# A spiking gate with a sparse feed-forward: new order in the opening, the test product behind six blocks, and another last group

### What does this kernel compute?

```python
def cond(inputs, initial_state):
    rates = relu(inputs) * 0.001
    def step(voltage, rate_t):
        for _ in range(4):
            voltage = voltage + rate_t
            spikes = floor(voltage)
            voltage = voltage - spikes
        return voltage, spikes          # the spikes of the last substep
    _, s = scan(step, initial_state, swapaxes(rates, 0, 1))
    return swapaxes(s, 0, 1) / 0.001

def ffn(h):                             # W1: 256x1024, W2: 1024x256
    return relu(h @ W1 + b1) @ W2 + b2

out = x + ffn(cond(x, cond_1024))
```

### What was edited?

- Opening: TensorE's first transposes wait for two constants in place of all, and GpSimd makes `ident` first. ScalarE makes `block_of` between the first two pairs of rates. The resting row's outer product is put ahead of, and between, the two halves of the transposes of group 1, in the order: bias product, blocks 0 to 3, first half, blocks 4 to 6, `weigh`, block 7, second half. The second half's rates of group 1 come behind the copy of the resting row.
- Groups 0 to 5: `weigh` of the next group stands behind six inner blocks in place of two. In group 6 it stands behind all eight in place of six.
- The load of the register that says whether further rounds are needed (`load_more`) stands ahead of `fill_slots`.
- Group 6: three outer blocks ahead of the last group's count in place of two; the last group is counted and transposed by parts (part 0, part 1), and there `b1` is transposed to a column once.
- Group 7: no bias products on TensorE. ScalarE adds `b1` in its Relu, block by block, and VectorE adds `b2` less the resting row as it copies the result out. `b2` is loaded once more, over all partitions.

```diff
@@ -210,6 +218,7 @@
             sp.dma_start(w1_sb[:], w1.rearrange("(k p) i -> p k i", p=P)).then_inc(w1_loaded, 16)
             load(2, 2)
             load(3, 3)
+            sp.dma_start(b2_rows[:], b2.rearrange("(a h) -> a h", a=1).to_broadcast([P, H])).then_inc(b2_spread, 16)
             for g in range(GROUPS):
                 it, k = divmod(g, RING)
                 sp.wait_ge(rested[k], it * 16 + 16)
@@ -249,11 +258,25 @@
                 pe.wait_ge(spikes_sure, g + 1)
                 if g:
                     pe.wait_ge(row_ready, g)
-                for t in range(TILES):
+                count_tiles(k, range(TILES)).then_inc(counted, 1)
+
+            def count_tiles(k, tiles):
+                for t in tiles:
                     for half in range(HK):
                         mm = nc.tensor.matmul(ps_cnt[:, t:t + 1], token_tile(k, half, t), ones[:, 0:1],
                                               start=(half == 0), stop=(half == HK - 1))
-                mm.then_inc(counted, 1)
+                return mm
+
+            def count_by_part(g, k, it):
+
+                pe.wait_ge(spikes_sure, g + 1)
+                pe.wait_ge(b1_kept, 1)
+                for q in range(PARTS):
+                    pe.wait_ge(spikes_made, g * PARTS + q + 1)
+                    mm = count_tiles(k, range(q * PTILES, (q + 1) * PTILES))
+                    if q == PARTS - 1:
+                        mm.then_inc(counted, 1)
+                    turn_spikes(g, k, it, q)
 
             def weigh(g, k, it):
 
@@ -307,11 +330,21 @@
                                           stop=(half == HK - 1 and i % HALF_I == HALF_I - 1))
                 return mm
 
-            def outer(i):
-                return nc.tensor.matmul(ps_y[:], hid[:, i], w2_sb[:, i], start=False, stop=(i == IK - 1))
+            def inner_alone(i):
+                for half in range(HK):
+                    mm = nc.tensor.matmul(ps_h[i // HALF_I][:, i % HALF_I], w1_sb[:, half, i * P:(i + 1) * P],
+                                          slot_in[:, half * SLOTS:(half + 1) * SLOTS], start=(half == 0), stop=(half == HK - 1))
+                return mm
+
+            def outer(i, first=False):
+                return nc.tensor.matmul(ps_y[:], hid[:, i], w2_sb[:, i], start=first, stop=(i == IK - 1))
 
             def outer_bias():
                 nc.tensor.matmul(ps_y[:], ones32[0:2], bias_rows[:], start=True, stop=False)
+
+            def load_more(g):
+                pe.wait_ge(place_step, g * 3 + 3)
+                return nc.tensor.value_load(extra[0:1, g % 2:g % 2 + 1], min_val=0, max_val=TILES)
 
             def further_rounds(g, n):
                 with pe.If(n):
@@ -333,42 +366,60 @@
                         mm.then_inc(x_sum, 1)
                         take(pe, x_next)
 
-            pe.wait_ge(consts_made, CONSTS)
+            pe.wait_ge(consts_made, 2)
             pe.wait_ge(cond_loaded, 16)
             for half in range(HK):
                 mm = nc.tensor.transpose(ps_cond[:, half, :], cond_sb[:, half * P:(half + 1) * P], ident[0:B, 0:B])
             mm.then_inc(cond_turned, 1)
             turn(0, 0, 0, [0])
             turn(0, 0, 0, [1])
+            pe.wait_ge(consts_made, CONSTS)
             pe.wait_ge(b1_step, 7)
             pe.wait_ge(block_step, 4)
             for n in range(2):
                 nc.tensor.matmul(ps_h[n][:].rearrange("p i s -> p (i s)"), b1_parts[:],
                                  block_of[:, n * HALF_I:(n + 1) * HALF_I].rearrange("p i s -> p (i s)"),
                                  start=True, stop=True).then_inc(rest_pre_ready, 1)
-            turn(1, 1, 0)
-            weigh(0, 0, 0)
-
             pe.wait_ge(w2_loaded, 16)
-            pe.wait_ge(rest_hid_ready, 2)
             pe.wait_ge(small_loaded, 16 * 2)
             pe.wait_ge(bias_cleared, 1)
             nc.tensor.matmul(ps_y[:], ones32[0:2], bias_rows[:], start=True, stop=False)
-            for i in range(IK):
+            pe.wait_ge(rest_hid_ready, 1)
+            for i in range(HALF_I):
+                outer(i)
+            turn(1, 1, 0, [0])
+            pe.wait_ge(rest_hid_ready, 2)
+            for i in range(HALF_I, IK):
                 mm = outer(i)
+                if i == IK - 2:
+                    weigh(0, 0, 0)
             mm.then_inc(y_ready, 1)
+            turn(1, 1, 0, [1])
             count(0, 0, 0)
             turn_spikes(0, 0, 0, 0)
             turn_spikes(0, 0, 0, 1)
             rank(0, 0, 0)
 
+            pe.wait_ge(place_step, 3)
+            more = nc.tensor.value_load(extra[0:1, 0:1], min_val=0, max_val=TILES)
             fill_slots(0, 0, 0)
             turn(2, 2, 0, [0])
             pe.wait_ge(w1_loaded, 16)
             for g in range(GROUPS):
                 it, k = divmod(g, RING)
-                pe.wait_ge(place_step, g * 3 + 3)
-                further_rounds(g, nc.tensor.value_load(extra[0:1, k % 2:k % 2 + 1], min_val=0, max_val=TILES))
+                further_rounds(g, more)
+                if g == GROUPS - 1:
+                    pe.wait_ge(slot_in_ready, g + 1)
+                    for i in range(IK):
+                        mm = inner_alone(i)
+                        if i % HALF_I == HALF_I - 1:
+                            mm.then_inc(pre_ready, 1)
+                    pe.wait_ge(y_used, g + 1)
+                    for i in range(IK):
+                        pe.wait_ge(hid_ready, g * 2 + i + 1)
+                        mm = outer(i, first=(i == 0))
+                    mm.then_inc(y_ready, 1)
+                    break
                 for n in range(2):
                     inner_bias(n)
                 pe.wait_ge(slot_in_ready, g + 1)
@@ -376,31 +427,37 @@
                     mm = inner(i, slot_in)
                     if i % HALF_I == HALF_I - 1:
                         mm.then_inc(pre_ready, 1)
-                    if i == (5 if g == GROUPS - 2 else 1):
+                    if i == (IK - 1 if g == GROUPS - 2 else 5):
                         ahead(g, 1, weigh)
                 ahead(g, 2, lambda g, k, it: turn(g, k, it, [1]))
                 pe.wait_ge(y_used, g + 1)
-                early = 2 if g == GROUPS - 2 else 0
-                if early:
+                if g == GROUPS - 2:
                     outer_bias()
-                for i in range(early):
-                    pe.wait_ge(hid_ready, g * 2 + i // HALF_I + 1)
-                    outer(i)
+                    pe.wait_ge(row_ready, g + 1)
+                    nc.tensor.transpose(ps_b1, b1_sb[:], ident[0:IK, 0:IK]).then_inc(b1_turned, 1)
+                    for i in range(IK):
+                        if i == 3:
+                            ahead(g, 1, count_by_part)
+                            ahead(g, 1, rank)
+                        if i == 5:
+                            more = load_more(g + 1)
+                            ahead(g, 1, fill_slots)
+                        pe.wait_ge(hid_ready, g * 2 + i // HALF_I + 1)
+                        mm = outer(i)
+                    mm.then_inc(y_ready, 1)
+                    continue
                 ahead(g, 1, count)
                 ahead(g, 1, lambda g, k, it: turn_spikes(g, k, it, 0))
                 ahead(g, 1, lambda g, k, it: turn_spikes(g, k, it, 1))
-                if not early:
-                    outer_bias()
-                for i in range(early, IK):
-                    if i == early + 1:
+                outer_bias()
+                for i in range(IK):
+                    if i == 1:
                         ahead(g, 1, rank)
-                    if early and i == 5:
-                        ahead(g, 1, fill_slots)
                     pe.wait_ge(hid_ready, g * 2 + i // HALF_I + 1)
                     mm = outer(i)
                 mm.then_inc(y_ready, 1)
-                if not early:
-                    ahead(g, 1, fill_slots)
+                more = load_more(g + 1)
+                ahead(g, 1, fill_slots)
                 ahead(g, 3, lambda g, k, it: turn(g, k, it, [0]))
 
         @block.scalar
@@ -485,9 +542,9 @@
             act.dma_start(b1_sb[:], b1.rearrange("(k p) -> k p", p=P)).then_inc(small_loaded, 16)
             act.dma_start(bias_rows[1:2], b2.rearrange("(a h) -> a h", a=1)).then_inc(small_loaded, 16)
             make_rates(0, 0, 0, [0])
-            make_rates(0, 0, 0, [1])
             act.wait_ge(block_step, 3)
             nc.scalar.copy(block_of[:], block_col[:].unsqueeze(2).to_broadcast([PARTS_K, IK, SLOTS])).then_inc(block_step, 1)
+            make_rates(0, 0, 0, [1])
             for n in range(2):
                 act.wait_ge(rest_pre_ready, n + 1)
                 relu(n).then_inc(rest_hid_ready, 1)
@@ -495,7 +552,6 @@
             open_full(0, 0, 0, 0)
             make_rates(1, 1, 0, [0])
             open_room(0, 0, 0, 0)
-            make_rates(1, 1, 0, [1])
             open_full(0, 0, 0, 1)
             open_room(0, 0, 0, 1)
 
@@ -503,6 +559,7 @@
             act.wait_ge(bias_cleared, 1)
```

(42 more changed lines are left out.)

### Where does the old version spend its time?

The page is one execution under the profiler, slowest core; times in us unless marked ns, Lnnn a source line. Parts: engine busy times, 40 slices in busy tenths (PEclk is TensorE's granted clock), DMA queues, the critical chain, the costliest instruction groups (busy, mean ns, idle before and its releaser), DMA issues.

```text
span 145.9 us, 2739 instructions
## 1 busy us (share of the span) xinstructions
PE 118.3 (81%) x1038; PEld 100.5 (69%) x1038; DVE 117.3 (80%) x167; ACT 100.3 (69%) x133; POOL 32.7 (22%) x48
## 2 busy tenths in 40 slices
PE   0655699586999699969987998789969989999910
PEld 0444467475978687959766977787859778879800
DVE  0499988699999999999999999999999999310000
ACT  4447991799986998599869886997599852441110
POOL 7870000330303330403050304030302040004040
PEclk9999999999999999999999999999999999999995
DMA  3999910089999999996999689999781888102002
GB/s 98 328 405 420 420 67 0 0 157 185 189 326 210 194 314 313 234 320 229 163 175 354 211 180 270 364 360 182 130 251 64 145 147 261 60 4 23 6 0 29
DMA packets 10247, 28.40 MB, mean 195 GB/s; under 512 B 1064, under 2 KB 3954, under 8 KB 10226
## 3 DMA queue, kind: packets, MB, share of 16 engines
q0 software_dynamic: 3328, 9.21, 37.3%
q1 hardware_dynamic: 6832, 18.88, 34.3%
q10 hardware_dynamic: 66, 0.04, 0.1%
HBM read 10.52 MB, written 9.44 MB: 137 GB/s over the span
## 4 chain that ended last, share of the span: by engine, by line
DVE 46%; PE 37%; ACT 6%; DMA 4%; issue 2%; POOL 1%; SPq 1%; POOLq 0%; DVEq 0%
DVE sums L558 29%; PE ps_y L311 12%; PE ps_h L305 11%; DVE third L577 7%; DMA x_sb<-in_x_dram 4%; DVE spikes L597 4%; PE ps_x L242 4%; DVE pick L627 3%; PE ps_s L278 2%; PE ps_y L314 2%; ACT rates L413 2%; PE ps_m L254 2%; ACT spikes_t L438 1%; PE ps_m L293 1%; POOL out_dram L762 1%
## 5 line engine op out<-in xcount | busy, mean ns | idle before, releaser
L558 DVE TENSOR_TENSOR_SCAN sums<-rates,v_scan 128x512 f32<-128x512 f32 x64 | 79.4, 1266 | 1.6 <-ACT rates L413 1.6
L311 PE MATMUL ps_y<-w_sb,hid 128*128 128x256 f32 x144 | 37.7, 414 | 0.0
L413 ACT ACTIVATE rates<-ps_x 128x1024 f32<-128x1024 f32 x32 | 31.0, 1024 | 4.8 <-PE ps_x L242 4.8
L311 PEld LDWEIGHTS ps_y<-w_sb,hid 128*128 128x128 f32 x144 | 27.9, 204 | 6.9 <-issue 3.3
L305 PE MATMUL ps_h<-slot_in,w_sb 128*128 128x128 f32 x256 | 31.9, 278 | 0.1
L305 PEld LDWEIGHTS ps_h<-slot_in,w_sb 128*128 128x128 f32 x256 | 30.5, 192 | 1.5
L762 POOL DMA_INDIRECT out_dram<-rows_out,row x8 | 14.2, 1779 | 52.2 <-issue 27.9
L242 PE MATMUL ps_x<-ident,x_sb 128*128 128x128 f32 x128 | 20.6, 312 | 3.4 <-DMA x_sb<-in_x_dram 2.3
L794 POOL DMA_DIRECT2D x_sb<-resting x8 | 10.1, 1320 | 55.3 <-PE ps_x L242 37.5
L242 PEld LDWEIGHTS ps_x<-ident,x_sb 128*128 128x128 f32 x128 | 16.8, 161 | 5.4 <-DMA x_sb<-in_x_dram 3.1
L577 DVE TENSOR_TENSOR third<-sums,rates 128x1024 f32<-128x1024 f32 x16 | 19.3, 1204 | 0.0
(11 more groups left out here) (70 smaller groups left out, 71.8 us busy)
## 6 DMA issues: line engine op xcount, KB each, us to landing
x_sb<-resting POOLq DMA_DIRECT2D x8, 1024.0 KB, 10.3
out_dram<-x_sb SPq DMA_DIRECT2D x16, 512.0 KB, 8.2
x_sb<-in_x_dram SPq DMA_DIRECT2D x15, 512.0 KB, 9.1
w_sb<-in_L_ffn_W_dram SPq DMA_DIRECT2D x2, 1024.0 KB, 9.8
x_sb<-in_x_dram SPq DMA_DIRECT2D x2, 256.0 KB, 3.5
out_dram<-rows_out,row POOLq DMA_INDIRECT x8, 7.0
cond_sb<-in_cond_dram ACTq DMA_DIRECT2D x1, 32.0 KB, 1.8
b_sb<-in_L_ffn_b_dram ACTq DMA_DIRECT2D x1, 4.0 KB
```

The lines of the kernel that those rows point to most:

```text
L311: return nc.tensor.matmul(ps_y[:], hid[:, i], w2_sb[:, i], start=False, stop=(i == IK - 1))
L413: nc.scalar.activation(rates[:, k % 2, half, q * PB:(q + 1) * PB].rearrange("p b (m t) c -> p (b m) t c", t=PTILES), ps_x[n % 2][:].rearra ...
L558: nc.vector.tensor_tensor_scan(out=sums[:, k % 2, half, b].rearrange("p s c -> p (s c)"), data0=r, data1=r, initial=v0_scan[:, half, bass. ...
```

### How fast was the old version?

| | |
|---|---|
| time, median of 3 runs | 147.69 us (146.91 to 148.5) |
| the profiled execution: time, span | 147.58 us, 145.9 us |
| TensorE busy | 118.3 us (81%) |
| VectorE busy | 117.3 us (80%) |
| ScalarE busy | 100.3 us (69%) |
| chain that ended last, by engine | VectorE 46%, TensorE 37%, ScalarE 6%, DMA 4% |
| load of `w2_sb` (opening) | issued at 2.83 us, landed 8.3 us later |
| first load of `x_sb` | issued at 0.82 us, landed 3.1 us later |

### What happened to the run time?

The kernel now needs 2.9% more time.

The changed kernel takes 151.51 us (median, 150.72 to 152.84), the kernel before beside it 147.3 us (146.57 to 148.5). The ratio is 1.0287, with a 95% interval of 1.0183 to 1.0391: slower by 2.9%, 4.2 us. The profiled execution took 151.52 us with a span of 149.8 us. Runs over 1.5% above the fastest of the same kernel are left out of the ratios, while the medians are over all runs.

What follows compares the result with a forecast made beforehand. VectorE was the limit until about 124.6 us, then TensorE's order. Opening -0.6, test product -0.3, bias products -1.05, register load +0.6 gave -1.35 us, from 147.69 to 146.3 us; range 144.8 to 148.1 us.

Steps and rivals of the forecast that it cites:

- the term of the sum for the register load between the pick and the gather: Last group: the register load now stands between the pick and the gather on TensorE; 0.6 us lost.
- the count was to be in time: Opening: resting row's product begun some 7 us earlier, so VectorE's 1.30 us wait before marking group 0 goes.
- VectorE to wait 1.5 us for the room gate: Opening: a new VectorE wait of about 1.5 us, against 2.1 us of waits that go; 0.6 us gained.
- the gate was said to come 2.7 us later: Opening: room gate, at 17.13 us before, some 2.7 us later behind the delayed transposes and rates of group 1.
- The test product behind six blocks: Inner blocks: TensorE's 5.7 us hold in five groups goes, VectorE hides nearly all; 0.3 us gained for the end.
- The two bias products that go: Tail: bias products of 0.43 us and 0.62 us leave the chain; 1.05 us gained together.
- The strongest way to the other side: Delayed rates hold VectorE 3 us in the opening, load costs a full microsecond before last gather: 149.3 us; slower chance 0.12.

### Why was the prediction wrong?

The prediction was 146.3 us, faster by 1.4 us, with a range of 144.8 to 148.1 us. Measured were 151.51 us against 147.3 us.

**The main cause is the register load ahead of each gather on TensorE.** Moved alone in the kernel before, it took that from 146.3 to 154.07 us, with its lowest run 3.0 us above the highest of the kernel before; put back alone in the changed kernel, it took that from a ratio of 1.0287 to one of 1.0126, 2.4 us of the 4.2. The step that failed is the term of the sum for the register load between the pick and the gather: it was put at 0.6 us lost, for the last group alone. The size was right for that place: the gather starts 0.73 us behind the spikes instead of 0.14. But the diff moves the load in every group, and the sum put the other places at nothing. Most of them do cost nothing: between VectorE's picks of groups 1 to 3 and 4 to 6 the changed kernel takes no longer than the one before. The opening does not. There the gather of the changed kernel began 1.67 us after the register's value was written, the first slots came late, the room gate of the next group stands behind them on ScalarE, and VectorE, the limit, stood 2.19 us (0.61 us with the load back, not at all in the kernel before). From the first pick to the second the changed kernel takes 17.40 us, with the load back 16.10 us, the kernel before 13.27 us.

Besides, TensorE stops in the middle of the inner blocks (the first layer), where the profile names no releaser: 2.9 us in the changed kernel, 3.8 us with the load moved alone, 7.4, 3.9 and 3.9 us in the three other kernels that have the load ahead (the changed kernel with its opening, its test product or its last groups put back; each of these three was profiled in an execution longer than its median). With the load behind the gather these stops are 0 us (kernel before, last groups changed alone), 1.0 us (load and test product back) and 2.7 us (load alone back).

The stops go with one kind of DMA packet, those of 16,384 bytes on the queue that brings instructions. All 13 stops end 2.2 to 2.5 us after such a packet starts (in the changed kernel 35.1 and 37.48 us, with the load moved alone 34.6 and 36.95 us), and the first stop of each kernel lies at the same place of the program, behind 10 to 12 of the 32 inner matmuls of a group. The first packet starts at 31.7 and 31.6 us in the two kernels without a stop, at 33.9 us in the two with the load back and the new opening, and at 34.6 to 35.7 us in the five with the load ahead. So the stops are waits for instructions, as far as the times bear it out. The packet is late with either of two changes: 2.8 us with the load moved alone, 2.3 us with the new opening where the load and the test product are back, and 1.2 us more with the load ahead in that opening. The Trainium skill, "Runtime: NRT & Kernel Launch", section "Instruction fetch mechanics", says that the sequencer fetches its instructions in 16 KiB blocks by a DMA queue of its own, and that a taken branch whose target isn't in the current window forces a fetch before execution goes on. The packets' size agrees, and each group here has a branch over its further rounds; no run shows whether its target lies outside the window. The same section calls the cost of a block boundary "mostly hidden"; the stops measured here, 0.71 to 3.85 us each, aren't. Why the moved load, or the new opening, makes that fetch later was not tried and stays open.

Point by point:

- In the opening the count was to be in time and VectorE to wait 1.5 us for the room gate, 0.6 us gained in all. As far as the first pick this held: the wait was 1.47 us, the pick came 0.8 us earlier. The size of the wait is partly luck: the gate was said to come 2.7 us later, and in the kernel before VectorE took it as soon as it was there, so 2.7 us would have been the wait; it came 1.6 us later (18.69 instead of 17.13 us). What was missed is behind it. TensorE had its work bunched early and was busy 0.99 and 0.37 us of the two stretches of 2 us from 20 to 24 us; its granted clock was 0.50 (1.2 GHz) from about 25 to 35 us, and the next gather, transposes and blocks ran at that. Two kernels that differ by the opening alone took 146.91 us (new) and 145.69 us (old); their intervals just overlap. So the opening is no gain, and a loss of about 1 us is likely but not shown.
- The test product behind six blocks was to free TensorE, with VectorE hiding nearly all of that, 0.3 us gained. The first half held (TensorE's wait is down to 0.2 us); the gain did not, and the sign is probably wrong. VectorE needs its result as well: it stood 1.84 us for it in group 1 and 2.8 us in all, 0 us before. With the load already back, putting this back too took the kernel from 148.03 to 146.91 us, with overlapping intervals. TensorE's pause for VectorE at the old place seems to have covered the waits for instructions too: in the kernel before, TensorE goes on from that pause at 34.84 us, 3.1 us after the packet's start.
- The two bias products that go were to give 1.05 us. Right: with the last groups changed alone the stretch from the last pick to the last DMA is 1.07 us shorter. In the changed kernel 0.40 us are left of it (12.52 against 12.92 us), the rest goes to the late gather, near the 0.6 us that were forecast for it. In whole kernels the gain isn't seen beyond the noise (ratio 0.9966, 0.9913 to 1.002).
- The strongest way to the other side (the delayed rates hold VectorE for 3 us and the load costs a full microsecond: 149.3 us) named the load, but at one place and at 1 us, where it cost 2.4 us in the changed kernel and over 6 us moved alone in the kernel before.

### What carries over to other kernels?

Here the work right behind a register load began 0.8 to 1.7 us after the loaded value was written, where TensorE had nothing else to do first. Look at every place where such a load stands, not only at the one on the final chain: in this kernel most of them cost nothing, and the opening, where the other engines wait for the first result behind the load, cost the most. Where the engine has nothing urgent behind it is the better place for the load. If an engine's pause for another one is taken away, ask what it had covered: here, by the times, a wait for instructions, and a result that the other engine needed early. Work that is taken forward to fill a gap can leave a thin stretch behind it; on TensorE look at the granted clock of that stretch before the gain is booked.

### What did the runs show that was not expected?

- Stops of TensorE between two matmuls of one unrolled loop, without a releaser: 0.71 to 3.85 us each, 0 to 7.4 us in all per trace.
- Their ends follow the instruction packet, not the time at which TensorE gets to the blocks: with the opening put back it was at the inner blocks 2 us earlier than in the changed kernel, the packet started at 35.1 us in both, and it went on at 37.47 and 37.48 us.
- Some stops are followed by half clock: 22 matmuls in 4.24 us behind a stop of 2.29 us, where 24 take 3.05 us without one.
- Undoing any one of three parts (opening, test product, last groups) while the load stayed ahead gave no time back (152.42, 152.92 and 153.66 us against 151.51 us); what they cost showed, as far as it did, only with the load out of the way.
- The load ahead of the gather costs nothing in the groups of the middle: between the picks of groups 1 and 3 the kernel with the load moved alone takes 28.98 us and the kernel before 29.17 us.
